# Two graphs' graph attention in interleaved halves in place of one graph after the other

### Which function is being tuned?

```python
x = _layernorm(x + L0_gnn(x, adj))        # normalised aggregation, linear, relu
x = _layernorm(x + L1_gnn(x, adj))        # four steps of a gated recurrent cell
x = _layernorm(x + L2_gnn(x, adj))        # attention, below
x = _layernorm(x + L3_gnn(x, adj))        # degree-normalised aggregation, linear

def L2_gnn(x, adj):                       # 512 nodes, 128 features a graph
    mask = minimum(1, adj + eye) > 0
    h = x @ W_pre
    logits = leaky_relu((h @ a_snd)[:, :, None] + (h @ a_rec)[:, None, :], 0.2)
    att = softmax(where(mask, logits, -1e9), axis=1)
    return einsum('bsr,bru->bsu', att, h)
```

### Which lines change?

On every engine the attention goes in the order X first half (tiles 0 and 1), Y first half, X second half, Y second half. TensorE's aggregations, ScalarE's logits and exponentials, VectorE's maxima and reciprocals and GpSimd's weightings are reordered; no operation is added, dropped or resized. On VectorE X's third and fourth maxima move behind Y's first two, and Y's statistics and attention terms (`post_res`, `attention_terms`) come ahead of them. On TensorE Y's broadcast comes ahead of X's first aggregations, and Y's residual (`att_lin_start(Y)`) moves behind Y's last aggregation.

```diff
--- before.py
+++ after.py
@@ -513,13 +513,14 @@
             last_times_wa(Y)
             att_lin_start(X)
             keep_warm(4, X)
-            att_agg(X, half(0))
             att_bcast(Y)
             keep_warm(4, Y)
+            att_agg(X, half(0))
+            att_agg(Y, half(0))
             att_agg(X, half(1))
+            att_lin(X)
+            att_agg(Y, half(1))
             att_lin_start(Y)
-            att_lin(X)
-            att_agg(Y, range(NT))
             l3_agg(X, (0,))
             att_lin(Y)
             l3_agg(X, (1,))
@@ -693,8 +694,8 @@
             step(4, after_r=[lambda: restore_diagonal(Y)])
             for q in range(5, STEPS):
                 step(q)
-            for s in GRAPHS:
-                for h in HALVES:
+            for h in HALVES:
+                for s in GRAPHS:
                     for t in half(h):
                         att_logits(s, t)
                     for t in half(h):
@@ -1027,25 +1028,22 @@
                 att_minus_leaky(s, h)
 
             att_maxima(X, 0)
-            att_max(X, 2)
             post_res(Y, 0)
             att_inverse(X, 0)
-            att_max(X, 3)
-            att_minus_max(X, 1)
-            att_minus_leaky(X, 1)
+            post_res(Y, 1)
             att_inverse(X, 1)
-            post_res(Y, 1)
             state_times_wa(Y)
             sum_times_wa(Y)
+            attention_terms(Y)
+            att_maxima(Y, 0)
+            att_maxima(X, 1)
+            att_maxima(Y, 1)
+            att_inverse(Y, 0)
+            att_inverse(Y, 1)
             att_inverse(X, 2)
-            attention_terms(Y)
             att_inverse(X, 3)
-            att_maxima(Y, 0)
-            att_maxima(Y, 1)
             att_agg_copy(X, 0)
             att_agg_copy(X, 1)
-            att_inverse(Y, 0)
-            att_inverse(Y, 1)
             att_moments(X, 0)
             att_inverse(Y, 2)
             att_inverse(Y, 3)
@@ -1174,14 +1172,14 @@
             norm_state(X, 1)
             inverse_std("gru", Y, 0)
             att_weight(X, 0)
+            inverse_std("gru", Y, 1)
             att_weight(X, 1)
-            inverse_std("gru", Y, 1)
-            att_weight(X, 2)
             norm_state(Y, 0)
-            att_weight(X, 3)
             norm_state(Y, 1)
             att_weight(Y, 0)
             att_weight(Y, 1)
+            att_weight(X, 2)
+            att_weight(X, 3)
             inverse_std("att", X, 0)
             att_weight(Y, 2)
             att_weight(Y, 3)
```

### Where does the old version spend its time?

The page is one execution under the profiler, slowest core; times in us unless marked ns, Lnnn a source line. Parts: engine busy times, 40 slices in busy tenths (PEclk is TensorE's granted clock), DMA queues, the critical chain, the costliest instruction groups (busy, mean ns, idle before and its releaser), DMA issues.

```text
span 133.6 us, 1808 instructions; the slowest of 8 cores (130.6 to 133.6 us)
## 1 busy us (share of the span) xinstructions
PE 114.2 (85%) x558; PEld 93.6 (70%) x558; DVE 95.5 (71%) x278; ACT 73.9 (55%) x151; POOL 56.1 (42%) x75
## 2 busy tenths in 40 slices
PE   0552997989999999999999999999999588999900
PEld 0441886868798787878788888888868476798700
DVE  0365754852888999998494867667999878784981
ACT  3372828885438564775647666555238749212251
POOL 3160707625596623304806330210393694621431
PEclk9997579999999999999999999999999999999996
DMA  3989970000000000000000000000000000000022
GB/s 77 255 210 261 406 222 10 0 0 5 2 0 0 0 0 5 0 0 0 0 0 0 7 0 0 0 0 0 0 2 5 0 0 0 0 0 0 0 74 85
DMA packets 3753, 5.43 MB, mean 41 GB/s; under 512 B 928, under 2 KB 2080, under 8 KB 3744
## 3 DMA queue, kind: packets, MB, share of 16 engines
q1 hardware_dynamic: 3744, 5.33, 13.6%
HBM read 4.80 MB, written 0.52 MB: 40 GB/s over the span
## 4 chain that ended last, share of the span: by engine, by line
PE 65%; DVE 17%; DMA 7%; issue 3%; SPq 2%; POOL 2%; POOLq 1%; ACT 0%; DVEq 0%
DMA a_raw_y<-in_adj 7%; PE b_u L350 6%; PE b_u L352 6%; PE b_u L351 5%; PE b_agg L300 4%; PE b_t L344 3%; PE b_r L351 3%; PE b_r L352 3%; PE b_r L350 3%; PE b_z L351 2%; PE b_z L350 2%; PE b_z L352 2%; PE b_r L300 2%; DVE stats_x L729 2%; PE b_xn L300 2%
## 5 line engine op out<-in xcount | busy, mean ns | idle before, releaser
L1110 POOL TENSOR_TENSOR rstd_x<-ve_x,exps 128x2 f32<-128x2 f32 x8 | 6.2, 769 | 16.0 <-DVE ve_x L737 10.4
L1143 POOL TENSOR_TENSOR hT_lo_y<-hT_y,hT_hi_y 128x512 fp32r<-128x512 f32 x4 | 5.5, 1378 | 13.2 <-ACT hT_hi_y L576 11.9
L1110 POOL TENSOR_TENSOR rstd_y<-ve_y,exps 128x2 f32<-128x2 f32 x8 | 5.7, 716 | 11.8 <-DVE ve_y L737 6.1
L621 ACT ACTIVATE uT_hi<-b_u 128x512 fp32r<-128x512 f32 x8 | 4.8, 598 | 9.4 <-PE b_u L352 9.4
L634 ACT ACTIVATE rg<-b_r,half_b 128x512 f32<-128x512 f32 x8 | 5.5, 688 | 7.7 <-PE b_r L352 7.7
L1143 POOL TENSOR_TENSOR hT_lo_x<-hT_x,hT_hi_x 128x512 fp32r<-128x512 f32 x4 | 5.2, 1292 | 9.9 <-ACT hT_hi_x L576 7.3
L845 DVE SCALAR_TENSOR_TENSOR rg<-rg,hb 128x512 f32<-128x512 f32 x8 | 6.5, 817 | 3.5 <-ACT rg L634 3.5
L834 DVE TENSOR_TENSOR uT_lo<-b_u,uT_hi 128x512 fp32r<-128x512 f32 x8 | 5.5, 689 | 4.6 <-ACT uT_hi L621 4.6
L1135 POOL TENSOR_TENSOR wh_lo<-whht,wh_hi 128x384 fp32r<-128x384 f32 x4 | 4.7, 1170 | 8.5 <-ACT wh_hi L551 8.5
L639 ACT ACTIVATE zg<-b_z,half_b 128x512 f32<-128x512 f32 x8 | 5.5, 688 | 4.7 <-PE b_z L352 4.7
L644 ACT ACTIVATE ng<-rg,bih 128x512 f32<-128x512 f32 x8 | 5.8, 725 | 2.8 <-DVE rg L850 2.6
(11 more groups left out here) (353 smaller groups left out, 384.3 us busy)
## 6 DMA issues: line engine op xcount, KB each, us to landing
a_raw_x<-in_adj SPq DMA_DIRECT2D x4, 256.0 KB, 4.5
a_raw_y<-in_adj SPq DMA_DIRECT2D x4, 256.0 KB, 9.2
wiht<-in_wiht SPq DMA_DIRECT2D x1, 768.0 KB, 10.0
whht<-in_whht SPq DMA_DIRECT2D x1, 768.0 KB, 9.6
x_x<-in_x SPq DMA_DIRECT2D x1, 256.0 KB, 6.5
x_y<-in_x SPq DMA_DIRECT2D x1, 256.0 KB, 9.5
w1t<-in_w1t SPq DMA_DIRECT2D x1, 256.0 KB, 9.0
out<-xo_x SPq DMA_DIRECT2D x2, 128.0 KB, 2.5
```

Of the source, the lines that this page charges most:

```text
L1110: nc.gpsimd.tensor_tensor(rstd[s][:, ts], ve[s][:, ts], exps[:, NT:NT + HT], ALU.pow)\
L1143: nc.gpsimd.tensor_tensor(hT_lo[s][:], hT[s][:], hT_hi[s][:].bitcast(F32), ALU.subtract)\
```

### What were the times without the change?

| | before |
|---|---|
| median of 3 runs | 134.95 us |
| profiled execution, its own time | 135.36 us |
| profiled execution, span of the slowest core (core 1) | 133.6 us |
| spans of all cores | 130.6 to 133.6 us |
| mean granted TensorE clock by core | 0.965 to 0.992 |
| TensorE busy | 114.2 us (85%) |
| VectorE busy | 95.5 us (71%) |
| ScalarE busy | 73.9 us (55%) |
| GpSimd busy | 56.1 us (42%) |

### What happened to the run time?

Slower: a run takes 4.3% more time than it did.

The changed kernel takes 140.60 us (median of 4 runs, 140.54 to 142.36) against 134.89 us for the kernel before in the same series (4 runs, 134.64 to 136.13): a ratio of 1.0426, 95% interval 1.0372 to 1.0480. It is slower by 5.7 us, and the forecast (138.3 us, at most 140.3) fell short of it.

What follows compares the result with a forecast made beforehand. TensorE was taken to set the pace until Y's linear ends: +2.0 us of later work, about 0.4 for a copy and about 1.2 for Y's second weights, stated together as +3.4 us, giving 138.3 us, range 136.7 to 140.3.

Steps and rivals of the forecast that it cites:

- Y's broadcast starts some 2 us sooner, but the last maximum comes no earlier: VectorE's queue: two of X's maxima (0.68 us each) leave the front, yet the last of eight still ends at about 111.
- TensorE idles until Y's first weights and resumes at about 111.7: TensorE, done with X's first two tiles by about 109, waits for Y's reciprocals, placed behind the last maximum on VectorE.
- From there 9.0 us of work, so +2.0 us: TensorE after resuming: six tile aggregations instead of four, plus linears, residual and third-layer aggregation; ends at 120.7, not 118.7.
- About 0.4 us for the copy ahead of X's linear and 1.2 us for Y's second weights: TensorE waits: X's linear for its aggregation's copy; Y's weights behind X's moments (VectorE) and root (GpSimd).
- The idle stretches could lower the granted clock and add more: TensorE: longer idle stretches could lower its granted clock and add time; no size given.
- ScalarE would end the last exponential later and not save this: ScalarE: twelve remaining pieces of about 0.7 from 107 on end the last exponential near 115.5, against 114.2 before.
- The strongest way to the other side, early terms that carry through to 133.8 us: Y's terms 2 us earlier carry through if Y's first half stays fed and X's second fills idle stretches; held unlikely.

### Why the prediction missed: right order of events, waits too small, a clock it named but did not price

The changed kernel took 140.60 us where 138.3 us (136.7 to 140.3) was forecast, 1.0426 times [1.0372, 1.0480] the kernel before. **The main cause of the loss is TensorE starving in the attention, because Y's reciprocals stand too far back in VectorE's queue and because TensorE, having waited for Y's first half, still owes X's second.** From Y's last recurrent state to the end of Y's attention linear ("the stage") the kernel before takes 18.66 us and the changed one 23.04 us at full clock, 4.38 us more. Moving two pairs of reciprocals, with nothing else changed but the weightings behind one pair, gave back 2.89 us of that (20.15 us); 1.49 us stayed.

The forecast is 2.3 us short. About 1.0 us lies in its sum for the stage (+3.4 where 4.38 was measured), about half of it in one wait; by the full-clock stage alone the time would have been about 139.3 us, an estimate (134.89 + 4.38), inside the range. The other 1.3 us agree with a lowered clock on the slowest core, to which the sum gave nothing.

Point by point:

- *Y's broadcast starts some 2 us sooner, but the last maximum comes no earlier.* Right, nearly. The broadcast started 5.55 us after Y's last state in place of 7.36, and of these 1.8 us the last maximum kept 0.3: it ended 10.7 us after that state, against 11.0 before.
- *TensorE idles until Y's first weights and resumes at about 111.7.* Right to 0.1 us: 11.74 us after Y's last state, which is 111.8 when counted on from that state's end in the kernel before (100.07). The trace shows a wait of 2.90 us. With Y's first two reciprocals ahead of the last maximum the wait was 1.90 us and the stage 0.99 us shorter.
- *From there 9.0 us of work, so +2.0 us.* Slightly small. On an undisturbed core TensorE needed about 9.3 us for it, run-in behind each wait included.
- *About 0.4 us for the copy ahead of X's linear and 1.2 us for Y's second weights.* The places were right, and the copy cost about 0.25 us, but the second size was too small: TensorE stood idle for 1.73 us there. The forecast took some 2 us from X's first linear half to these weights and 0.45 us of work to fill them, which is 1.55 and not 1.2; the trace has 2.17 and 0.44 us. Between the two lay moments, two reciprocals, X's root (0.72 us, ahead of Y's weightings in GpSimd's queue) and the weighting, although the sum of the last exponential was there 3.8 us before its reciprocal was issued. Putting those reciprocals and their weightings first cut the stage by 1.90 us, the largest single effect measured. The forecast's total of +3.4 also loses 0.2 by its own terms (2.0 + 0.4 + 1.2 = 3.6).
- *The idle stretches could lower the granted clock and add more.* Named, given no term in the sum: as far as the profiled execution shows, this is the step that put the result above the range. In the profiled execution three of eight cores ran Y's first aggregations, behind a 2.90 us wait, at half clock (granted 0.50, that is 1.2 in place of 2.4 GHz) and took 1.5 to 1.7 us more; one of them was the slowest core. The kernel's time is that of its slowest core, so a risk on each of eight cores comes close to a cost of the kernel. In the kernel before no core had it in this stretch.
- *ScalarE would end the last exponential later and not save this.* Later it was, though less than forecast (15.0 us after Y's last state, where 14.2 was measured before and 15.4 forecast), and it was no bound: with both pairs of reciprocals moved the savings added up without any wait for ScalarE taking over.
- *The strongest way to the other side, early terms that carry through to 133.8 us.* It did not come. Early terms alone, on the order all of X and then all of Y, changed the stage by -0.13 us at full clock, and the kernel still took 1.0156 times [1.0049, 1.0263] the time of before, with the clock lowered on four cores.

What is shown of the clock, and what is not. Products added in the first two waits kept the clock there, but it fell on three cores behind the third wait of 1.73 us, and the time did not change (1.0412). With the reciprocals moved and no products added, the clock was low on seven of eight cores somewhere in the stage, at a cost on one of them; with products added to that kernel all eight kept it, at 20.13 to 20.16 us. So filling the idle stretches keeps the clock, in one profiled execution of each kernel; a gain in time is not shown: it was 1.0106 [1.0006, 1.0207], against 1.0185 [1.0118, 1.0252] without the products. The cost for a core whose clock falls ahead of work on the path is shown core by core (24.7 against 23.0 us); its share of the median's 5.7 us is not isolated. The rest above 4.38 us, 1.3 us, agrees with it. The Trainium skill, page "TensorE: Matmul & The Clock Gate", section "What's actually happening", states that the gate has two levels and judges by a period that runs freely, unrelated to the kernel. The trace agrees on the two levels (0.50 of full over 2 us on one core, 1.00 on its neighbour), and that cores with the same instructions and the same 2.90 us wait differ fits a period unrelated to the kernel.

On the queues, the Trainium skill, page "TensorE: Matmul & The Clock Gate", section "Architectural detail: the array is 16× 32×32, not 1× 128×128", states that VectorE and ScalarE work strictly in order. The trace agrees: a pair of reciprocals, 0.22 us in all, with its input ready at 109.14 was issued at 110.48, when the maximum in front of it was through.

The 1.49 us that stayed: with both pairs of Y's reciprocals moved TensorE still resumes only 10.75 us after Y's last state and then runs nearly without a break for 9.4 us. In the order all of X, then all of Y it has X's second half done by then (it starts at 8.8 us), and the last 7.5 us of the 18.66 suffice. The interleaved order resumes 0.45 us earlier there and has 1.94 us more to do. Early terms without interleaving gave 18.53 us, so what stayed comes with the interleaved order; no kernel here tells whether TensorE's part of it or ScalarE's weighs more, or what moving Y's first reciprocals up further, ahead of Y's third maximum, would give (they are issued 0.34 us after their input is ready).

### What carries over to other kernels?

When two chains are interleaved on in-order engines, look for small operations (here reciprocals of 0.15 us) whose inputs are ready long before their turn: each can hold up the engine that sets the pace by the length of what stands in front. Taking the second chain's first half early does not help unless the engine at the bottleneck has enough of the first chain to do meanwhile, since the work it puts off comes due later. Where a change opens idle stretches on TensorE, put a term for a halved clock into the sum (here 1.5 to 1.7 us on a core that it hit in work on the path), and on a multi-core kernel judge it by the slowest core; per-core stage times, from one event to another, show it where the median doesn't.

### What was not expected of the hardware?

- Idle stretches well under 3 us, between bursts of products, were followed by a halved clock on some cores. A wait of 2.10 us ahead of the broadcast was followed by it, in X's first aggregations, on three cores of eight with the changed kernel and on six with Y's reciprocals moved. The wait of 1.73 us ahead of Y's second weights was followed by it on three, with products added in the two waits before it. The kernel before, with waits of 1.33, 0.58 and 0.54 us there, kept its clock on all eight. One execution of each was profiled.
- A low clock can be free: on cores 1, 5 and 7 of the changed kernel it stretched X's first aggregations and shortened the wait behind them from 2.90 to about 1.24 us, and the stage took the same 23.05 us.
- Cores with identical instructions and the same waits, in one execution, differ in whether and where their clock falls.
